# Two-layer gated cross-attention: the dense K/V stage spread over its neighbours, layer-two weights split once, probabilities rounded by ScalarE

**Profiler page.** How to read it: one execution, slowest core, us unless ns; L and a number is a source line. 1 busy time by engine, 2 the same in 40 slices (tenths; PEclk the granted TensorE clock), 3 DMA queues, 4 the chain that set the end, 5 groups by cost and what they waited for, 6 DMA issues and landing times. The chain is left out here.

```text
span 2691.3 us, 37493 instructions
## 1 busy us (share of the span) xinstructions
PE 2502.6 (93%) x13544; PEld 1568.0 (58%) x13544; DVE 1605.1 (60%) x3621; ACT 914.7 (34%) x1284; POOL 640.8 (24%) x630
## 2 busy tenths in 40 slices
PE   7899999999999999889978998999999999999997
PEld 4334433453344333279975676777767666776765
DVE  5656776667665766133334666676655666556664
ACT  1444444444444445423322222222222322223221
POOL 3000000000000000000013555444545554453543
PEclk8899999999999999989988898999989999999998
DMA  5130300021001100056661122211222221222200
GB/s 159 39 100 5 93 15 1 4 60 49 1 1 39 24 1 2 0 188 246 241 211 47 51 61 49 61 41 51 49 61 56 53 69 30 54 49 61 57 12 20
DMA packets 136347, 162.36 MB, mean 60 GB/s; under 512 B 67799, under 2 KB 114399, under 8 KB 136163
## 3 DMA queue, kind: packets, MB, share of 16 engines
q1 hardware_dynamic: 134578, 150.14, 20.3%
q0 software_dynamic: 1584, 9.84, 1.1%
HBM read 102.10 MB, written 41.44 MB: 53 GB/s over the span
## 5 line engine op out<-in xcount | busy, mean ns | idle before, releaser
L1593 DVE CUSTOM_DVE_ANT_0 junk<-PS,mq 128x400 bf16<-128x400 f32 (+1 forms) x1024 | 557.7, 573 | 224.1 <-PE PS L1153 215.4
L1464 ACT ACTIVATE PT<-PS 128x1024 f32<-128x1024 f32 (+1 forms) x416 | 424.8, 1023 | 503.6 <-PE PS L1220 503.3
L1518 ACT ACTIVATE PT<-PS 128x512 f32<-128x512 f32 (+1 forms) x480 | 263.9, 595 | 796.9 <-DVE PL L1730 714.5
L1730 DVE TENSOR_TENSOR PL<-PT,PH 128x1024 fp32r<-128x1024 f32 (+1 forms) x240 | 318.1, 1326 | 259.3 <-POOL PH L1064 258.7
L1064 POOL CAST PH<-PT 128x1024 fp32r<-128x1024 f32 (+1 forms) x240 | 250.3, 1043 | 629.3 <-ACT PT L1518 556.8
L1153 PE MATMUL PS<-KX,QX 96*128 96x400 bf16 (+1 forms) x1024 | 329.3, 342 | 11.7 <-DVE RC L1617 6.4
L1219 PE MATMUL PS<-QX,KX 98*128 98x512 bf16 (+1 forms) x832 | 321.9, 387 | 7.2 <-DMA QX<-NMT 7.2
L1220 PE MATMUL PS<-mT,identb 128*128 128x512 bf16 (+1 forms) x832 | 320.6, 385 | 0.0
L1708 DVE TENSOR_REDUCE pm<-PS 128x1 f32<-128x466 f32 x512 | 300.6, 635 | 23.9 <-PE PS L1322 22.1
L1235 PE MATMUL PS<-PT,VX 128*32 128x256 f32 (+1 forms) x3328 | 269.5, 396 | 15.1 <-ACT OS L1471 8.1
L1322 PE MATMUL PS<-K1H,Q1H 96*128 96x466 f32 x512 | 209.3, 434 | 17.6 <-DVE pm L1708 8.2
(11 more groups left out here) (196 smaller groups left out, 3814.8 us busy)
## 6 DMA issues: line engine op xcount, KB each, us to landing
VD<-KO SPq DMA_DIRECT2D x48, 384.0 KB, 2.4
KD<-KO SPq DMA_DIRECT2D x36, 384.0 KB, 2.9
WqF<-in_wq SPq DMA_DIRECT2D x16, 768.0 KB, 4.7
WoF<-in_wo SPq DMA_DIRECT2D x16, 768.0 KB, 5.6
KX<-KS SPq DMA_DIRECT2D x192, 50.0 KB, 2.2
C<-in_ctxT POOLq DMA_DIRECT2D x3, 3202.0 KB, 14.3
K1H<-KD SPq DMA_DIRECT2D x16, 600.4 KB, 5.1
K1L<-KD SPq DMA_DIRECT2D x16, 600.4 KB, 7.0
```

Source lines behind the costliest of these rows:

```text
L1464: ae.activation(PT[0:w, m % 2, :], PS[0:w, 2 + 2 * (m % 2):4 + 2 * (m % 2), :].rearrange("p a n -> p (a n)"), ACT.Exp, scale=D0 ** -0.5).t ...
L1518: ae.activation(PT1[0:w, h * BANK:(h + 1) * BANK], PS[0:w, st_bank(2 * m + h), :], ACT.Exp, scale=D1 ** -0.5).then_inc(exp1_done, 1)
L1593: ve.tensor_tensor_reduce(junk[:, bank_of[step], 0:w], PS[:, bank(step), 0:w], mq[:, row % QT, s:s + w], 1.0, MASKED, ALU.add, ALU.max, pm ...
L1730: ve.tensor_tensor(PL1[0:w, m % 2, :], PT1[0:w, :], PH1[0:w, m % 2, :].bitcast(F32), ALU.subtract).then_inc(p1_lo, 1)
```

**Old kernel.**

| what | value |
|---|---|
| time, median of 3 runs | 2697.45 us (2694.77 to 2697.83) |
| profiled execution | 2693.11 us, span 2691.3 us |
| granted TensorE clock, mean | 0.94 |
| TensorE (PE) busy | 2502.6 us, 93% |
| VectorE (DVE) busy | 1605.1 us, 60% |
| ScalarE (ACT) busy | 914.7 us, 34% |
| GpSimd (POOL) busy | 640.8 us, 24% |
| layer two: exponential, ScalarE, 128x512 (L1518) | 480 times, 595 ns |
| layer one: exponential, ScalarE, 128x1024 (L1464) | 416 times, 1023 ns |
| layer two: `PH`, GpSimd, 128x1024 (L1064) | 240 times, 1043 ns |
| layer two: `PL`, VectorE, 128x1024 (L1730) | 240 times, 1326 ns |
| TensorE's idle time ended by `PL`, 1450 to 2600 us | 6.0 us in 9 waits |

**Computes.**

```python
# x (4, 256, 512), ctx (4, 1601, 512), all float32
x = x + tanh(g_xattn[0]) * attention0(layernorm(x), ctx, mask)   # 32 heads of 16, 8 KV groups
x = x + tanh(g_ffn[0])   * lora_ffn(layernorm(x))
x = x + tanh(g_xattn[1]) * attention1(layernorm(x), ctx)         # 16 heads of 96, 4 KV groups
x = x + tanh(g_ffn[1])   * routed_lora(layernorm(x))
def attention1(lat, ctx):
    hidden = concat([ctx, lat], axis=1)                          # 1857 keys
    q, k, v = lat @ Wq.T, hidden @ Wk.T, hidden @ Wv.T
    return softmax(q @ k.T / sqrt(96)) @ v @ Wo.T                # per head; 4 heads share k and v
```

**Change tried.** The dense products (`KP`) become steps of the order: nine of them stand between the dependent steps at the end of layer one, the others run along with layer two's start (first layer norm, group 0's projections and score maxima). They use four PSUM banks instead of eight. The first two context chunks and Wk, Wv are split by GpSimd during layer one's last batch. Wq and Wo are split once per KV group during the dense stage and stored to DRAM (WQD, WOD); each group loads both parts. `PT1` has two buffers. `PH` is a ScalarE copy behind the two exponentials of its tile. The SBUF tiles are laid out in another order.

```diff
@@ layer one's end @@
         o.other(("copyout", B * G0 - 1))
+        o.dense(1)
         o.item(("DEN", B * G0 - 1))
+        o.dense(2)
         o.item(("Y", b, 0))
         o.item(("Y", b, 1))
...
+        o.dense(2)
+        o.other(("xn", b, 1))
+        o.dense(1)
+        o.item(("TX", b, 1, 0))
+        o.item(("TX", b, 1, 1))
+        o.dense(1)
+        o.item(("AX", b))
+        o.dense(1)
+        o.item(("F", b, 0))
+        o.item(("F", b, 1))
@@ layer two's start @@
+        n = first + 2
+        for g in reversed(range(G1)):
+            put(n, ("wq_in", g), ("wo_in", g), ("wqh", g), ("wql", g), ("woh", g), ("wol", g))
+            put(n + 6, ("wq_out", g), ("wo_out", g))
+            n += 9
+        put(dense // B + 4, ("k", 0), ("var", 0, 0), ("root", 0, 0))
+        put(dense // B + 5, ("xn", 0, 0))
...
+        for step in (("K", 0), ("Q", 0, 0), ("Q", 0, 1), ("V", 0, 0), ("V", 0, 1)):
+            put(n, step)
+            n += 1
+        put(n, ("wq", 1))
+        while o.dense_done < dense:
+            for step in at.get(o.dense_done, []):
...
+            o.dense(1)
+            o.piece()
@@ TensorE, one dense product @@
+                if i >= len(KBANK):
+                    te.wait_ge(kv_lo, i + 1 - len(KBANK))
@@ SyncE, weights of a group @@
+                    sp.wait_ge(ring1_ready, made1["Q", G - 1, 1])
+                    for hl, w in enumerate((WqH, WqL)):
+                        sp.dma_start(w[:].rearrange("p c n -> p (c n)").bitcast(F32), WQD[G % G1, hl]).then_inc(wq_loaded, 16)
@@ GpSimd @@
-                if kind == "PH":
-                    m = step[1]
-                    w = KT1[m % T1][1]
-                    pool.wait_ge(exp1_done, 2 * (m + 1))
-                    if m >= 2:
-                        pool.wait_ge(pv1_done, m - 1)
                     apart(pool)
-                    nc.gpsimd.tensor_copy(PH1[0:w, m % 2, :], PT1[0:w, :]).then_inc(pool1_done, 1)
@@ ScalarE, layer two @@
-                    if m >= 1:
-                        ae.wait_ge(p1_lo, m)
-                    ae.activation(PT1[0:w, h * BANK:(h + 1) * BANK], PS[0:w, st_bank(2 * m + h), :],
+                    if m >= 2:
+                        ae.wait_ge(p1_lo, m - 1)
+                    ae.activation(PT1[0:w, m % 2, h * BANK:(h + 1) * BANK], PS[0:w, st_bank(2 * m + h), :],
                                   ACT.Exp, scale=D1 ** -0.5).then_inc(exp1_done, 1)
+                elif kind == "PH":
+                    m = step[1]
+                    w = KT1[m % T1][1]
+                    ae.wait_ge(exp1_done, 2 * (m + 1))
+                    if m >= 2:
+                        ae.wait_ge(pv1_done, m - 1)
+                    ae.copy(PH1[0:w, m % 2, :], PT1[0:w, m % 2, :]).then_inc(ph_done, 1)
```

More of the change, by code:

```diff
@@ L95, in part, with dense @@
             self.plan.append(step)
+    def dense(self, n):
+        for _ in range(n):
+            self.other(("KP", self.dense_done))
+            self.dense_done += 1
     def item(self, step):
@@ L210, in beside @@
                 put(n + 2 + 5 * i, ("V", b + 1, i))
-            put(n + 19, ("ctx", b + 2))
+            if b + 2 < B:
+                put(n + 19, ("ctx", b + 2))
             for g in range(G0):
                 put(max(n + 20, (g + 1) * NT), ("vx", b + 1, g))
+        else:
+            put(6, ("first_in",))
+            for i in range(8):
+                put(16 + 3 * i, ("first_split", i))
         return at
@@ L258, in tail @@
         o.other(("copyout", B * G0 - 1))
+        o.dense(1)
         o.item(("DEN", B * G0 - 1))
+        o.dense(2)
         o.item(("Y", b, 0))
         o.item(("Y", b, 1))
[L262 to L265, removed]
+        o.other(("var", b, 1))
+        o.other(("root", b, 1))
+        o.dense(2)
[8 more added lines that the diff above has]
+        o.item(("F", b, 1))
     start_up()
@@ L327, in piece, with second_layer @@
         return True
-def second_layer(B, G1, NT, NS, QT, KC):
+def second_layer(B, G1, NT, NS, QT, first, dense):
     o = Order1(B, G1, NT, NS)
+    o.dense_done = first
     NG = B * G1
@@ L354, in start_up, with put @@
     def start_up():
[L355 to L359, removed]
-            o.other(step)
[L361 to L370, removed]
+        at = {}
+        def put(n, *steps):
+            at.setdefault(n, []).extend(steps)
+        n = first + 2
[5 more added lines that the diff above has]
+        put(dense // B + 5, ("xn", 0, 0))
+        put(dense // B + 7, ("TX", 0, 0, 0))
+        put(dense // B + 8, ("TX", 0, 0, 1))
+        for step in (("K", 0), ("Q", 0, 0), ("Q", 0, 1), ("V", 0, 0), ("V", 0, 1)):
[4 more added lines that the diff above has]
+            for step in at.get(o.dense_done, []):
+                if step[0] in RING:
+                    o.item(step)
+                else:
+                    o.other(step)
+            o.dense(1)
+            o.piece()
+        for step in (("ones",), ("v", 0)):
+            o.other(step)
         while o.closed == 0:
@@ L382, in beside @@
         if G + 1 < NG:
[L383 to L390, removed]
+            put(0, ("k", G + 1), ("v", G + 1), ("K", G + 1), ("Q", G + 1, 0))
+            put(1, ("Q", G + 1, 1))
             if G + 2 < NG:
[L392 to L395, removed]
+                put(2, ("wq", G + 2))
         if G >= 1:
@@ L556, in flamingo_kernel @@
         C = sb("C", [P, KC, N0], F32, mA)
+        mU = ExitStack()
+        LAN = sb("LAN", [P, 4, D], F32, mU)
+        LB = sb("LB", [P, 4, D], F32, mU)
+        GE = sb("GE", [P, 4, TILES, RANK], F32, mU)
+        mU.close()
+        KS = sb("KS", [P, 3, N0 + N0 % 2], BF16, mA)
+        QS = sb("QS", [P, 3, HQ], BF16, mA)
+        VS = sb("VS", [P, len(KT0), P], F32, mA)
+        RS = sb("RS", [P, 2, BANK], F32, mA)
+        Wq = sb("Wq", [P, KC, D], F32, mA)
+        Wk = sb("Wk", [P, KC, P], F32, mA)
+        Wv = sb("Wv", [P, KC, P], F32, mA)
+        QX = sb("QX", [R0 + 2, G0, HQ], BF16, mA)
+        KX = sb("KX", [R0 + 2, G0, N0], BF16, mA)
         XN = sb("XN", [P, QT, D], F32, mA)
@@ L788, in flamingo_kernel, with kv_bank, bank1, used1 @@
         NPR = [sum(p[1] <= n for p in products) for n in range(len(chunks))]
+        opens = [i == 0 or products[i - 1][1] != products[i][1] for i in range(len(products))]
+        EARLY = 2
+        KBANK = (2, 3, 4, 6)
+        def kv_bank(i):
+            return KBANK[i % len(KBANK)]
+        order1 = second_layer(B, G1, T1, NS, QT, order.dense_done, len(products))
+        plan1, made1 = order1.plan, order1.made
+        lns1 = {step[1:]: n for n, step in enumerate(s for s in plan1 if s[0] == "var")}
+        his1 = {step: n for n, step in enumerate(s for s in plan1 if s[0] in ("V", "K", "Q")
+                                                 or s[0] == "TX" and s[2] == 0)}
+        pools1 = {step: n for n, step in enumerate(s for s in plan1 if s[0] in ("wqh", "wql", "woh", "wol",
+                                                                               "osh", "osl", "ones"))}
+        CW2 = CH1[0][1]
+        def bank1(step):
+            return FREE_BANKS1[order1.bank[step]]
+        def used1(step):
+            return order1.turn[step] + 1
         def st_bank(i):
@@ L840, in _, with load_chunk, dense_product, products_stored @@
             sp.dma_start(gcol[:], gate_rep).then_inc(loaded_gcol, 16)
+            def load_chunk(n):
+                b, c = chunks[n]
+                s, w = CHK[c]
+                if n >= 3:
+                    sp.wait_ge(kv_ready, NPR[n - 3])
+                sp.dma_start(CF[:, n % 3, :, 0:w], ctxT[b, :, s:s + w].rearrange("(c p) n -> p c n", p=P)
+                             ).then_inc(loaded_c[n % 3], 16)
+            def dense_product(i):
+                kind, n, b, c, at = products[i]
+                if opens[i] and 3 <= n + 2 < len(chunks):
+                    load_chunk(n + 2)
+                s, w = CHK[c]
+                sp.wait_ge(kv_lo, i + 1)
+                if kind == "K":
+                    skip = w - 449 if c == len(CHK) - 1 else 0
+                    sp.dma_start(KD[b, :, at * P:(at + 1) * P, s + skip:s + w].rearrange("h p n -> p h n"),
+                                 KO[:, i % 6, :, skip:w].bitcast(F32)).then_inc(kv_stored[i % 6], 16)
+                else:
+                    rows = min(P, w - at)
+                    sp.dma_start(VD[b, :, s + at:s + at + rows, :].rearrange("h p n -> p h n"),
+                                 KO[0:rows, i % 6, :, 0:KVW].bitcast(F32)).then_inc(kv_stored[i % 6], 16)
+            def products_stored(n):
+                for i in range(6):
+                    sp.wait_ge(kv_stored[i], 16 * len(range(i, n, 6)))
             for step in plan:
                 kind = step[0]
-                if kind in ("stackq", "stack"):
+                if kind == "KP":
+                    dense_product(step[1])
+                elif kind == "first_in":
+                    sp.wait_ge(ring_ready, made["V", B - 1, (NT0 - 1) // 4])
```

(187 more changed lines are left out.)

274 lines of the change are left out of this document (95 added, 179 removed).

**Forecast.** TensorE, busy 93% of the span, was taken to set the time, with its idle time and reduced clock to be won. 50 + 30 + 37 = 117 us took 2697 to 2580 us, range 2530 to 2635 in 8 of 10 cases.

**Effect.** Change in run time: -6.7%.

| what | before | after |
|---|---|---|
| time, median | 2696.2 us | 2515.89 us (2510.91 to 2523.0) |
| ratio, 95% interval | 1 | 0.9333 (0.9307 to 0.9359) |
| profiled execution, span | 2693.11 us, 2691.3 us | 2523.0 us, 2521.2 us |
| granted TensorE clock, mean | 0.94 | 0.971 |
| PE, DVE, ACT, POOL busy | 93, 60, 34, 24% | 96, 63, 47, 6% |

A forecast was written before the change was run, and what follows sets the result against it.

The forecast's parts named there:

- The sum of 117 us: Whole kernel: 50 us at the dense stage's seam, 30 us of PH waits and 37 us of boundary clock in layer two.
- 50 us at the seam: Either side of the dense stage: two thirds of 74 us, from 41 us idle and at most 33 us clock, won.
- 67 us in layer two: Layer two's steady part: 30 us fewer waits for PH plus 37 us of clock regained at group boundaries.
- the 21.4 us wait for the row maxima is untouched: Layer two: TensorE's 21.4 us wait for row maxima was expected to remain after the change.
- only half of the clock lost at the boundaries comes back: Layer two's 15 group boundaries: of 75 us lost to clock, half, 37 us, counted as gain.
- 30 us of the waits for PH would go: Layer two: of 35.8 us waiting for GpSimd's rounding, 30 us go with ScalarE rounding and weights arriving split.
- the second buffer brings little alone: Layer two: second probability buffer removes ScalarE's wait for PL, but TensorE waits only 6 us for PL.
- The 33 us of clock in this term: Seam, three windows from 1100 to 1450 us: reduced clock costs at most 15 + 6 + 12 = 33 us.
- The way to a slower kernel: ScalarE's in-order work holds TensorE 0.6 us more in 240 tiles, 144 us, giving about 2725 us; slower: 0.04.

**Why the prediction was wrong, and what was right.**

The main cause of the measured 180 us is that TensorE is held up less in layer two, above all at the 15 boundaries between its groups of 15 key tiles, so that it idles less and its clock falls less often. Three parts of the change did that: the next group's projections and score maxima start earlier, the rounding PH (the high part of the probabilities) no longer stands behind weight splits on GpSimd, and the probabilities have two buffers. Added to the kernel before, without the spread dense stage and without splitting the weights once, these three made it 148 us faster (2546.4 us); in layer two's steady part TensorE ran at a granted clock of 0.98 to 0.99 where it had been 0.92 to 0.94.

Point by point:

- The direction was right, and so was the place: idle time and clock of TensorE. The sum of 117 us was made of two wrong terms that partly cancel: 50 us at the seam (the stretch on either side of the dense stage), measured 10.9, and 67 us in layer two, measured 159. Of the 67 us, 30 were idle time and 37 clock; measured were 73 us less idle time and 86 us less busy time for the same 5131 matmuls.
- The step that failed most: that the 21.4 us wait for the row maxima is untouched, so that only half of the clock lost at the boundaries comes back. The change moves the projections K and Q of the next group from tiles 1 to 4 to tiles 0 and 1 and holds the maxima back for 8 us instead of 16, in the count of time that the list of steps keeps. At the boundary shown 11 reductions of VectorE stood in a row before, 6.42 us, and three after. Those 21.4 us were also only the end of what the reductions cost: ahead of it TensorE started only eight matmuls in 5.4 us at the boundary shown, and over the layer the weight loads of the score maxima waited 37.4 us for the reductions, after not at all. With the old placement of these steps put back alone, the changed kernel took 2594.9 us, 79 more than with the new one, and the wait for the row maxima was back at 21.7 us. Which of the lines moved brings most of this was not measured.
- That 30 us of the waits for PH would go was right: TensorE's wait for PH fell from 36 us to 2. But the reason was half right. With PH alone given back to GpSimd, and the weights still split only once, the changed kernel took 2527.7 us, 12 more. The splits on the queue ahead of PH made it late, not GpSimd's speed: one PH takes 1043 ns there and 1049 ns on ScalarE.
- That the second buffer brings little alone was wrong. It was read from TensorE's wait for the remainder PL, 6 us. ScalarE's wait for PL was 675.8 us: with one buffer the exponential of the next tile waits for this tile's remainder, and each delay of VectorE or GpSimd is handed round that ring. Taking only the second buffer out of the changed kernel cost 43 us; adding it alone to the kernel before brought 29 us, though ScalarE's wait for PL fell to 2.4 us there. So neither wait gave the size.
- Adding up the parts was wrong as well. Added singly to the kernel before, placement, PH on ScalarE and the second buffer bring 37, 37 and 29 us, 103 in all; together they bring 148. Placement and PH together bring 101 us where 74 is their sum. Two waits stood at the boundaries. In the kernel before with the new placement alone, where the wait for the maxima is down to 2.5 us, the clock still fell to 0.76 and 0.68 in 6 us windows of a boundary; in the changed kernel with the old placement, where the one for PH is gone, to 0.79. In the changed kernel, with both gone and two buffers, it stayed at 1.00 at the boundary shown.
- The 50 us at the seam: the idle time at 1100 us was filled (20.3 us before, 1.7 after), but 16.7 us of waits for product buffers and one of 13.1 us for the first row maxima took its place. Both follow the DMA: the stores of products landed after 11.9 us in the median while the weights were stored and loaded beside them, 2.7 us behind that and 2.4 us in the kernel before, and the maxima, ready at 1413.5 us, were issued at 1421.0 us behind V and the expert weights. That these transfers are the cause is read from the trace; no run took them away. The 33 us of clock in this term were also too many from the start, as they were counted over idle time as well: over TensorE's busy time in the same three windows they are 25 us.
- The way to a slower kernel, ScalarE's order holding TensorE 0.6 us in each tile, did not come: TensorE waits for ScalarE's PH for 2.1 us in all from 1440 to 2400 us.

The Trainium skill says in "PSUM — Partial Sum Buffer", section "Engine vs sequencer instructions", that the queues of ScalarE, VectorE and GpSimd are strictly first in, first out. The trace of the kernel before with only the new placement agrees: at a boundary the exponentials that a PH reads ended at 1877.9 us, and it began at 1880.9 us, right behind a subtraction of 1.26 us for Wo that it does not need.

Between the kernel before with the three parts (2546.4 us) and the changed kernel (2515.9 us) lie 30 us. The two profiled spans, 2544.9 and 2521.2 us, differ by 12.3 us ahead of layer two's first scores and by 11.4 us behind them. The first share is the seam's. The second should belong to the weights being split once and to the small moves of order that go with it; no run held those apart, and the 7 us by which the changed kernel's profiled execution exceeds its median are assigned to neither.

**What to carry to other kernels.**

Where a list drawn up beforehand sets the order of the work, a moved line in it is as much a change of the kernel as a moved instruction: look in the timeline for side work that piles up at the end of a period, and ask whether the diff starts it earlier. When several waits stand at the same place and the clock falls there, forecast them together, since removing one leaves the clock loss to the others. A list of waits can hide a stretch in which an engine starts few instructions: count the matmuls of a window too. A buffer is to be looked at from the engine that fills it as well as from the one at the end of the chain, but its worth has to be measured: here a wait of 675.8 us went, and 29 us came of it.

**What the runs showed that was not expected.**

The clock fell at boundaries though the single waits of TensorE were short: at most 2.9 us in the kernel before (1450 to 2600 us), and in the changed kernel with the old placement at most 1.6 us for the maxima and 1.9 us for score banks. The waits do not show the stretch ahead of the fall: with the old placement put back, TensorE started eight matmuls from 1844.9 to 1850.2 us, and two windows of 6 us from 1848 us on show 0.79 and 0.92.

In the changed kernel the clock still falls, at another place. Of the 150 windows of 6 us from 1500 to 2400 us ten are below 1.00, and in all ten TensorE is busy for the full 6.00 us. Each holds, or begins within 6 us of the start of, one of 14 runs of 16 one-column matmuls that stand ahead of the reciprocals, as here:

```profile
1905.23 1.94 PE L1422 MATMUL PS<-one,OS 1*128 1x1 f32 x16
```

```profile
1908.00:1914.00 6.00, 6.00 (x21) 4.52 (x20) 4.39 (x7) 2.73 (x4) 0.00 (x0) 0.72 0.00 0
```

Seven of the 14 runs have such a fall at or behind them. No experiment moved them, so it is not shown that they bring it about.

A 128x1024 rounding of float32 costs ScalarE and GpSimd the same, 1049 and 1043 ns, so the choice between them goes by what else is on their queues.
